# Offset attention with a split skewed store and one product unit moved to DVE, dispatch in groups of eight, top-1 experts with PE one tile ahead

### What is the reference?

```
# offset attention: each token looks back by 36 offsets, 0..32, 48, 64, 96
# (larger offsets fall before token 0 and are masked)
j = pos[None, :] - deltas[:, None]
kg, vg = k[:, :, max(j, 0)], v[:, :, max(j, 0)]
scores = einsum('bhnd,bhond->bhon', q, kg * (1 + scale_embed)) / sqrt(HD) + eff_pb
attn = softmax(where(j >= 0, scores, -inf), axis=2)
out = einsum('bhon,bhond->bhnd', attn, vg) * if_gain
h = h + (out * sigmoid(x @ W_gate + b_gate)) @ W_out + b_out      # x = layernorm(h)

# top-1 mixture: x = layernorm(h), E = 8 experts, hidden width 512
scores = softmax(x @ Wg + bg);  sc, idx = top_k(scores, 1)
y[idx == e] = relu(x @ W1[e] + b1[e]) @ W2[e] + b2[e]
h = h + y * sc
```

### Which lines change?

In offset attention the skewed store of the 33 near offsets is split by rows: rows 0 to 63 are issued by SP as before, rows 64 to 124 by ACT after its fourth exponential of the group. The unit of the far offsets (0, 48, 64, 96; four short products) moves from POOL to DVE, ahead of DVE's last unit. In dispatch the work goes in eight groups of eight sequences, from moments to scatter; every expert has a fixed region of rows, so that a slot is known as soon as its group is counted. ACT, not DVE, normalizes, directly into the rows. The fill of all of the sorted rows goes away; 256 empty rows are put at each region's end instead, and a table gives each tile its first row. In the last stage PE does the first matmul of tile i, transposes tile i+1, then does the second matmul of tile i-1; the fetched weights have four buffers instead of two.

```diff
+REGION = N + TILE
+EMPTY_TILE = E * REGION
+SPARE = EMPTY_TILE + TILE
...
     UNITS = [("dve", 0, 3), ("pool", 0, 0), ("dve", 0, 2), ("dve", 0, 1),
-             ("dve", 1, 3), ("pool", 1, 2), ("pool", 1, 1), ("pool", 1, 0), ("pool", 2, 0)]
+             ("dve", 1, 3), ("pool", 1, 2), ("pool", 1, 1), ("pool", 1, 0), ("dve", 2, 0)]
     NU = len(UNITS)
     PIECES = [(0, 1), (1, 2), (2, 4), (4, 8), (8, NG)]
+    SP_ROWS = 64
+    STORES = 2 + NO - NLOC
     LAST_OF = [max(u for u in range(NU) if UNITS[u][1] == c) for c in range(NCH)]
-    SLOT = {u: sum(v[0] == UNITS[u][0] for v in UNITS[:u]) for u in range(NU)}
-    DVE_UNITS = [u for u in range(NU) if UNITS[u][0] == "dve"]
+    DVE_UNITS = [0, 2, 3, 8, 4]
+    POOL_UNITS = [1, 5, 6, 7]
+    SLOT = {u: (DVE_UNITS if UNITS[u][0] == "dve" else POOL_UNITS).index(u) for u in range(NU)}
     NDVE, NPOOL = (sum(v[0] == who for v in UNITS) for who in ("dve", "pool"))
...
-                sp.dma_start(bass.AP(d.tensor, (PAD - OFF_LOCAL) * row, [[row + col, L], [row, NLOC], [1, BH]]),
-                             probs[p][:, 0:NLOC].rearrange("n o b h -> n o (b h)")).then_inc(skewed[p], 16)
+                sp.dma_start(bass.AP(d.tensor, (PAD - OFF_LOCAL) * row, [[row + col, SP_ROWS], [row, NLOC], [1, BH]]),
+                             probs[p][0:SP_ROWS, 0:NLOC].rearrange("n o b h -> n o (b h)")).then_inc(skewed[p], 16)
                 for j in range(NLOC, NO):
                     sp.dma_start(bass.AP(d.tensor, (PAD - OFFS[j]) * row, [[row + col, L], [1, BH]]),
                                  probs[p][:, j].rearrange("n b h -> n (b h)")).then_inc(skewed[p], 16)
             def as_matrices(g, p, w):
-                T.wait_alone(sp, skewed[p], 16 * (1 + NO - NLOC) * (w + 1))
+                T.wait_alone(sp, skewed[p], 16 * STORES * (w + 1))
...
+            def along_diagonals(g, p, w):
+                row, col = L * BH, BH
+                d = T.diagonals[p]
+                T.wait_alone(act, exp_done, GB * (g + 1))
+                if at_least(g, 2):
+                    T.wait_alone(act, dense_in[p], 64 * w)
+                act.dma_start(bass.AP(d.tensor, (PAD - OFF_LOCAL) * row + SP_ROWS * (row + col),
+                                      [[row + col, L - SP_ROWS], [row, NLOC], [1, BH]]),
+                              probs[p][SP_ROWS:L, 0:NLOC].rearrange("n o b h -> n o (b h)")).then_inc(skewed[p], 16)
...
                     exponential(g - 1, 1 - p, 2)
                     exponential(g - 1, 1 - p, 3)
+                    along_diagonals(g - 1, 1 - p, w - 1 + p)
...
                     products_of(g, p, DVE_UNITS[3])
+                    products_of(g, p, DVE_UNITS[4])
                     add_bias(g, p, 0)
...
+    WB = 2 * GB
+    NW = B // WB
...
-            sp.dma_start(T.slot_rows[0:NTILES * TILE, :].rearrange("(i n) c -> n i c", n=128),
-                         over(empty[:], NTILES * TILE // 128)).then_inc(emptied, 16)
+            sp.dma_start(T.slot_rows[EMPTY_TILE:EMPTY_TILE + TILE, :].rearrange("(i n) c -> n i c", n=128),
+                         over(empty[:], TILE // 128)).then_inc(emptied, 16)
             sp.dma_start(T.experts[:], t["m_pack"]).then_inc(experts_in, 16)
             sp.dma_start(T.expert_b2[:], t["m_b2"].rearrange("e d -> (e d)").partition_broadcast(128)
                          ).then_inc(experts_in, 16)
-            sp.wait_ge(emptied, 16)
+            sp.wait_ge(ends_done, 1)
+            for e in range(E):
+                row = sp.value_load(end_row[0:1, e:e + 1], min_val=e * REGION, max_val=e * REGION + N)
+                sp.dma_start(T.slot_rows[bass.ds(row, TILE), :].rearrange("(i n) c -> n i c", n=128),
+                             over(empty[:], TILE // 128)).then_inc(emptied, 16)
+            sp.wait_ge(emptied, 16 * (E + 1))
             sp.wait_ge(padded, 16)
             sp.wait_ge(experts_in, 32)
...
+            def rstd_of(w):
+                pool.wait_ge(mv_done, WB * (w + 1))
+                if w >= 1:
+                    pool.wait_ge(z_done, w)
+                pool.tensor_tensor(var_eps[:], mv[:, :, 1], eps[:], ALU.add).then_inc(eps_added, 1)
+                pool.tensor_scalar(neg_mean[:], mv[:, :, 0], -1.0, None, ALU.mult).then_inc(negated, 1)
+                pool.wait_ge(eps_added, w + 1)
+                pool.tensor_tensor(rstd[:], var_eps[:], neg_half[:], ALU.pow).then_inc(rstd_done, 1)
+                pool.wait_ge(rstd_done, w + 1)
+                pool.wait_ge(negated, w + 1)
+                pool.tensor_tensor(shift_by[:], neg_mean[:], rstd[:], ALU.mult).then_inc(shift_done, 1)
+            def dispatch(w):
+                pool.wait_ge(h_copied, w + 1)
+                pool.wait_ge(score_done, w + 1)
+                pool.wait_ge(slot_done, w + 1)
+                if w == 0:
+                    pool.wait_ge(consts, 11)
+                    pool.wait_ge(padded, 16)
+                for b in range(w * WB, (w + 1) * WB):
+                    pool.indirect_dma_start(out=T.slot_rows,
+                                            out_offset=bass.IndirectOffsetOnAxis(ap=slot[:, b:b + 1], axis=0),
+                                            in_=rows[:, b, :], in_offset=None).then_inc(dispatched, 16)
+            rstd_of(0)
             pool.iota(rows[0:L, :, 2 * D:2 * D + 1].bitcast(I32), pattern=[[L, B], [0, 1]], base=0,
                       channel_multiplier=1).then_inc(consts, 1)
-            def finish(g, p):
-                pool.wait_ge(mv_done, GB * (g + 1))
-                pool.tensor_tensor(var_eps[p][:], mv[p][:, :, 1], T.eps[:], ALU.add).then_inc(eps_added, 1)
-                pool.wait_ge(eps_added, g + 1)
-                pool.tensor_tensor(rstd[p][:], var_eps[p][:], T.neg_half[:], ALU.pow).then_inc(rstd_done, 1)
-            with pool.Fori(0, NG // 2) as k:
-                finish(2 * k, 0)
-                finish(2 * k + 1, 1)
-            pool.wait_ge(h_copied, NG)
-            pool.wait_ge(score_done, 1)
-            pool.wait_ge(slot_done, 1)
-            pool.wait_ge(consts, 9)
-            pool.wait_ge(emptied, 16)
-            pool.wait_ge(z_copied, NG)
-            pool.wait_ge(padded, 16)
-            for b in range(B):
-                pool.indirect_dma_start(out=T.slot_rows,
-                                        out_offset=bass.IndirectOffsetOnAxis(ap=slot[:, b:b + 1], axis=0),
-                                        in_=rows[:, b, :], in_offset=None).then_inc(dispatched, 16)
+            rstd_of(1)
+            for w in range(NW):
+                if w + 2 < NW:
+                    rstd_of(w + 2)
+                dispatch(w)
...
-            pe.wait_ge(step, 1)
-            pe.matmul(p_logits[:], ones_row[:], over(b_gate[:], B), start=True, stop=False, skip_group_check=True)
+            def places(w):
+                pe.wait_ge(hot_done, w + 1)
+                if w >= 1:
+                    pe.wait_ge(placed, w)
+                pe.matmul(p_place[:], earlier[:], hot[:], start=True, stop=False, skip_group_check=True)
+                for b in range(WB - 1):
+                    last = pe.matmul(p_place[:, b + 1:WB, :], all_ones[:], over(hot[:, b, :], WB - 1 - b),
+                                     start=False, stop=(b == WB - 2), skip_group_check=True)
+                last.then_inc(counts_made, 1)
+                pe.wait_ge(hot_summed, w + 1)
+                if w >= 1:
+                    pe.wait_ge(started, w + 1)
+                pe.matmul(p_count[:], all_ones[:], hot_sum[:], start=(w == 0), stop=True,
+                          skip_group_check=True).then_inc(counts_made, 1)
             transposes(0, 0)
-            transposes(1, 1)
             route(0, 0)
-            with pe.Fori(1, NG // 2) as k:
-                transposes(2 * k, 0)
-                route(2 * k - 1, 1)
-                transposes(2 * k + 1, 1)
-                route(2 * k, 0)
-            route(NG - 1, 1)
-            pe.wait_ge(hot_done, 1)
-            pe.wait_ge(consts, 2)
-            pe.matmul(p_total[:], all_ones[:], hot_bf[:], start=True, stop=True).then_inc(counts_made, 1)
-            pe.matmul(p_before[:], earlier[:], hot_bf[:], start=True, stop=True).then_inc(counts_made, 1)
+            for w in range(NW):
+                if w + 1 < NW:
+                    transposes(w + 1, (w + 1) % 2)
+                places(w)
+                if w + 1 < NW:
+                    route(w + 1, (w + 1) % 2)
...
+            def normalize(w):
+                act.wait_ge(shift_done, w + 1)
+                for b in range(WB):
+                    last = act.activation(rows[0:L, w * WB + b, 0:D], T.H[:, w * WB + b, :], ACT.Identity,
+                                          bias=shift_by[:, b:b + 1], scale=rstd[:, b:b + 1])
+                last.then_inc(z_done, 1)
+            def keep_zT(w, p):
+                if w >= 2:
+                    act.wait_ge(logits_made, w - 1)
+                for i in range(2):
+                    act.wait_ge(zT_made, 2 * w + i + 1)
```

(243 more changed lines are left out.)

163 lines of the change are left out of this document (45 added, 118 removed).

### What does the profiler show before the change?

How to read it: one execution, slowest core, us unless ns; L and a number is a source line. 1 busy time by engine, 2 the same in 40 slices (tenths; PEclk the granted TensorE clock), 3 DMA queues, 4 the chain that set the end, 5 groups by cost and what they waited for, 6 DMA issues and landing times. The chain is left out here.

```text
span 1654.2 us, 29655 instructions
## 1 busy us (share of the span) xinstructions
PE 1070.1 (65%) x8133; PEld 705.3 (43%) x8133; DVE 856.1 (52%) x2249; ACT 580.3 (35%) x1838; POOL 1000.1 (60%) x928
## 2 busy tenths in 40 slices
PE   5448888886711117675517999999995750078885
PEld 4315555554211115453402554555453550067775
DVE  4736666666867972111135766776672670023332
ACT  2239898984100113121102333333321330034442
POOL 4947777774300557777749988988880327624443
PEclk9769999998755558787857999999998655589998
DMA  3120000001600104333360444444344562223321
GB/s 69 37 93 13 0 0 0 0 1 31 174 8 0 7 3 98 69 50 68 31 116 11 85 84 71 74 79 85 61 83 81 165 214 106 96 75 85 82 83 31
DMA packets 167674, 104.12 MB, mean 63 GB/s; under 512 B 99449, under 2 KB 160133, under 8 KB 166468
## 3 DMA queue, kind: packets, MB, share of 16 engines
q1 hardware_dynamic: 148885, 81.87, 22.2%
q0 software_dynamic: 16896, 21.23, 6.3%
q10 hardware_dynamic: 1839, 0.36, 0.1%
HBM read 53.95 MB, written 50.41 MB: 63 GB/s over the span
## 5 line engine op out<-in xcount | busy, mean ns | idle before, releaser
L1847 POOL TENSOR_TENSOR oa_prod_pool<-oa_q,oa_k 128x1680 f32<-128x1680 f32 (+7 forms) x128 | 297.5, 2365 | 54.1 <-ACT oa_q L2083 41.6
L701 ACT ACTIVATE at_probs<-at_p_s,at_neg_top 125x125 f32<-125x125 f32 x512 | 178.8, 382 | 37.5 <-DVE at_neg_top L769 37.4
L505 POOL TENSOR_TENSOR at_probs<-at_probs,at_inv_sum 125x500 f32<-125x500 f32 x128 | 127.8, 1019 | 57.5 <-DVE at_inv_sum L774 57.5
L2679 POOL DMA_INDIRECT out_dram<-tp_result,tp_token x80 | 79.8, 998 | 123.3 <-DVE tp_result L2772 111.1
L2190 DVE TENSOR_TENSOR oa_prod_dve<-oa_p_q,oa_k 128x1728 f32<-128x1728 f32 (+1 forms) x64 | 127.8, 2003 | 8.6 <-ACT oa_k L2090 8.6
L1457 POOL DMA_INDIRECT h_rows<-ec_y,ec_rows_out x64 | 100.6, 1572 | 24.3 <-issue 22.9
L1950 PE MATMUL oa_p_zk<-oa_dense,oa_v_ones 125*32 125x125 f32 x1024 | 91.7, 528 | 35.4 <-DMA oa_dense<-diagonals 35.4
L701 ACT ACTIVATION_READ_ACCUMULATOR at_probs<-at_p_s,at_neg_top 125x1 f32 x512 | 114.5, 224 | 0.0
L1146 POOL TENSOR_TENSOR ch_numbers<-ch_hot_lo,ch_seq_no 125x2048 bf16<-125x2048 bf16 x8 | 42.5, 5314 | 106.5 <-DVE ch_hot_lo L1341 106.5
L2740 ACT ACTIVATE tp_hidden<-tp_p_hidden,tp_now 128x256 f32<-128x256 f32 x160 | 70.8, 474 | 98.4 <-PE tp_p_hidden L2704 98.4
L584 PE MATMUL at_p_s<-at_k_heads,at_q 64*125 64x500 f32 x256 | 72.7, 641 | 37.0 <-ACT at_probs L701 35.4
(11 more groups left out here) (343 smaller groups left out, 2614.6 us busy)
## 6 DMA issues: line engine op xcount, KB each, us to landing
slot_rows<-di_empty SPq DMA_DIRECT2D x1, 10320.0 KB, 45.1
tp_rows<-slot_rows SPq DMA_DIRECT2D x40, 258.0 KB, 2.7
diagonals<-oa_probs SPq DMA_DIRECT2D x16, 515.6 KB
oa_dense<-diagonals SPq DMA_DIRECT2D x16, 500.0 KB
oa_dense<-diagonals SPq DMA_DIRECT2D x16, 372.0 KB
experts<-in_m_pack_dram SPq DMA_DIRECT2D x1, 4112.0 KB, 51.2
ec_w<-in_e_w_dram SPq DMA_DIRECT2D x16, 256.0 KB, 3.3
diagonals<-at_zeros SPq DMA_DIRECT2D x2, 1953.1 KB
```

The costliest lines, as they stand in the source:

```text
L505: pool.tensor_tensor(probs[f][:], probs[f][:], over(inv_sum[:, b, half * HALF:(half + 1) * HALF], L, 2), ALU.mult).then_inc(divided, 1)
L701: last = act.activation(probs[f][:, j, :], scores_of(p, f)[:, j, :], ACT.Exp, bias=neg_top[:, b, h:h + 1], scale=-1.0, accum_out=row_sum[: ...
L1847: last = pool.tensor_tensor(prod_pool[SLOT[u]][:, a:e, :, lo:L], query_window(q_sb[p], e - a, lo), key_window(p, e - a, first, lo), ALU.mult)
L2679: pool.indirect_dma_start(out=T.out_rows, out_offset=bass.IndirectOffsetOnAxis(ap=token[a][:, s:s + 1], axis=0), in_=result[a][:, s, :], i ...
```

### What were the times without the change?

| | before |
|---|---|
| median of 3 runs | 1656.04 us (1655.61 to 1658.26) |
| profiled run, its span | 1656.05 us, 1654.2 us |
| PE busy | 1070.1 us (65%) |
| DVE busy | 856.1 us (52%) |
| ACT busy | 580.3 us (35%) |
| POOL busy | 1000.1 us (60%) |
| DMA | 104.12 MB, mean 63 GB/s |
| offset attention, 1120 to 1160 us | of 40 us: PE 39.17, DVE 26.01, ACT 12.85, POOL 32.29; clock 1.00; DMA 0.47 |
| dispatch, 1320 to 1360 us | of 40 us: PE 26.59, DVE 29.49, ACT 16.28, POOL 9.48; clock 0.50 |
| dispatch, 1400 to 1440 us | of 40 us: PE, DVE, ACT 0.00, POOL 30.30 |
| top-1 tiles, 1520 to 1560 us | of 40 us: PE 35.11, DVE 15.39, ACT 17.56, POOL 17.89; clock 1.00 |

### What was predicted before the run?

Each stage had its own limit: PE in offset attention, POOL in dispatch, PE's relu waits in the top-1 tiles. 1656 - 20 - 35 - 22 = 1579, put at 1581 us for some hidden wait; range 1560 to 1606.

### What happened to the run time?

Slower: a run takes 8.9% more time than it did.

The kernel became slower: 1803.69 us median of 4 runs (1801.12 to 1805.74) against 1655.82 us (1655.6 to 1658.26, with one more run of the kernel before), a ratio of 1.0889 with a 95% interval of 1.0870 to 1.0907. The profiled span grew from 1654.2 to 1799.4 us, by 145.2 us. The stages can be cut apart at the first DMA of each: H's load opens offset attention, the gate weights' load opens dispatch, the first tile's load opens the top-1 tiles.

The account below looks back on a forecast made before the run.

Parts of the forecast that it names:

- -20 us for offset attention: Offset attention: two queues shorten the store, hiding PE's dense-load waits and shortening the drain; -20 us if they run side by side.
- -35 for dispatch: Dispatch: grouped work lets the first scatter go at 1315 and the last near 1407 instead of 1441.95; -35 us.
- -22 for the top-1 tiles: Top-1 tiles: a matmul of the next tile covers PE's wait for the relu; 40 tiles x 0.55 = -22 us.
- near 7 us: Offset attention: store issue to load issue, 12.6 us for one group on one queue, expected with two queues.
- -5 if they share one limit: Offset attention: the stage's smaller gain, -5 us, should the two queues share one limit; no separate chance given.
- half busy: Offset attention: the DMA engines' state during the 12.6 us from store to load, given beside the expected two-queue gain.
- -16 was forecast: Offset attention: gain from hiding PE's waits for the dense load, 16.3 us in 14 waits; -16 us.
- -4 was: Offset attention: gain in the two groups that drain at the end, where nothing covers the store; -4 us.
- no gain, no loss: Offset attention: moving the far unit from idle POOL to DVE, some 1.5 us on DVE, changes nothing.
- nearly 40: Top-1 tiles: PE's busy time out of 40 us, up from 35.1, once the relu wait is covered.
- The way named for the slower side: Offset attention: ACT held in its issue, PE waits some 8 us in each of 16 groups; +128, about 1727 us; slower 0.03.

### Why was the prediction wrong?

The forecast was 1581 us, faster by 75; the kernel takes 1803.69 us. It was a sum of three terms for three stages: -20 us for offset attention, -35 for dispatch, -22 for the top-1 tiles. The first had the wrong sign, the second was nearly right, and the third was twice too large.

**The main cause: 61 rows on one DMA engine.** The prediction said that two queues should bring the store of a group's probabilities, and with it the load that waits for it, from 12.6 us "near 7 us", worth -20 us. It priced the halves by bytes and queues and never asked over how many engines each half is spread. The split after row 64 leaves ACT 61 rows, a prime number, which run at a flat 11 GB/s with a tenth of the 16 engines' time. From the store's issue to the load's it is then 34.1 us instead of 12.6, since SP holds back the load until the store has landed, and this time plus 1.9 us is the stage's period: 36.0 us a group instead of 24.1. With 16 groups offset attention grew from 458.9 to 646.6 us, by 187.7 us. Proof by one row: cut after row 65, so that ACT has 60 rows, the same kernel takes 1586.44 us, 217 us less. With the store put back undivided and all else left as changed it takes 1610.28 us.

**Not the queue.** With both parts issued by SP the kernel takes 1829.04 us with 64 and 61 rows (one run), and 1588.7 us with 65 and 60. The number of rows decides, on either queue, and the second queue is worth nothing measurable once the rows divide well. The reservation in the prediction, "-5 if they share one limit", had the right doubt about the wrong thing.

**The clue stood in the profile before.** The undivided store of 125 rows ran at a flat 53 to 55 GB/s with the engines at a share of 0.47. I read "half busy" as room for a second queue. It was 5 engines' worth: 53 / 5 is 10.6 GB/s each, and one engine gives 11 as measured with 61 rows, two give 22 with 62 rows. The share itself overstates the engines, 0.47 x 16 = 7.5 here and 0.096 x 16 = 1.5 for one; the rates and the packet counts are the safer reading. The divisor rule of the Trainium skill ("DMA: Bandwidth & Descriptors", section "Why a DMA increments its semaphore by 16 and not by 1") says 5 for 125, 1 for 61, 2 for 62 and 15 for 60; the rates at 125, 61 and 62 rows agree with it. At 60 and 65 rows no flat rate can be read, since the parts overlap. There the packet counts agree: a store of 60 rows has 15 packets more than its data, one of 61 rows 1 and one of 62 rows 2, which is read as one closing packet for each engine.

**The goal of the split was sized well.** Cut so that the rows divide (65 and 60), offset attention takes 430.4 us; undivided, 454.3. That is -23.9 us for the term of -20, by the mechanism that was named: PE's waits for the dense load shrink from 15.1 us to 1.8 before 1240 us, where -16 was forecast, and from 17.3 us to 9.7 behind it, in the drain of the last two groups, where -4 was. That this kernel's 1586.44 us also lies close to the forecast of 1581 is in part luck: against the kernel before its offset attention gained 28.5 us and not 20, which makes up for over half of what the other two stages fell short.

**The moved product unit: right.** The prediction said "no gain, no loss" of moving the far offsets' products to DVE: with the undivided store and the unit on DVE, offset attention takes 454.3 us against 458.9 with it on POOL. From 1120 to 1160 us PE is busy 38.18 of 40 us there and DVE 28.73.

**Dispatch: right, 5 us too large.** Forecast -35, measured -30.1, by grouping the work so that POOL's scatters start early. The first scatter went 17.9 us after the stage's first DMA (forecast 17), the last 93.5 us after the first (92), and the first tile load 11.7 us after the last scatter was issued, where it had been 9.8 us; why it takes longer stays open.

**Top-1 tiles: the wait went, another came.** Forecast -22, measured -11.6. The step that failed took PE's wait for the relu, 21.4 us in 35 tiles (23.3 us in 39 over the whole stage), as pure gain. It did vanish. But PE's busy time rose from 35.1 of 40 us to 37.0, not to "nearly 40": PE now wants each tile's rows before it finishes the tile ahead, and there are still four row buffers, each refilled only after its result is done: after the first tile PE waited 10.0 us in 16 pieces for that load. 23.3 less 10.0 is 13.3, near the 11.6 measured. That the buffers cause this is read from the order of the trace, and was not tested by itself.

**The way named for the slower side.** The prediction gave 0.03 to slower, by ACT being held in its issue. With 61 rows ACT's 16 issues of the store took 0.225 us at the median and 3.83 us at the longest, so ACT was not held. The slow side came through the data's landing, and none of the forecast's rivals had that.

### What carries over to other kernels?

Before a DMA is split, count the rows of each part: the number of parts or queues matters less than how many of the 16 engines each part divides into, and 61 rows, a prime number above 16, put all of it on one. A flat bandwidth under a partial engine share can be a count of engines and not spare room: compare it with what one engine gives for that packet size, here 11 GB/s for runs of 128 bytes. And where a transfer's landing gates the next issue on the same sequencer, its time becomes the loop's period as soon as it is the longest thing in it, so the price of a slow half is paid in every turn.

### What did the runs show of the hardware?

- One DMA engine moved 128-byte runs at 11 GB/s, about 12 ns each (1788 packets in 21 us), and the rate followed the number of engines: 11, 22 and 53 GB/s with 61, 62 and 125 rows.
- A store of 61, 62 and 60 rows had 1, 2 and 15 packets of 4 bytes beside its data (2014, 2048 and 1995 packets in all), the largest divisors up to 16.
- One queue slowed the other: ACT's 62 rows moved at 100 packets a us while SP's queue moved 1649 packets in 6 us, and at 148 a us while SP's moved 162 in 7 us.
- SP can stand in the issue of a later store behind a slow one: 24.21 us for the three far stores behind 61 rows, 4.76 us in the kernel with 65 and 60 rows. ACT, which issued one store a group, was held 0.225 us at the median with 61 rows.
- PE's granted clock fell with its idle time: 1.00 from 1120 to 1160 us with 60 rows on ACT, 0.96 with 62, 0.79 with 61. Slower matmuls are not seen for it: by the profile, which models their ends, the matmuls behind the dense load took 528 ns each with 61 rows and 529 ns with 60, from 900 to 1240 us. In the group shown the clock stood at 0.50 from 1105 to 1111 us, mostly while PE still waited.
